# 24 filler products of loaded weights between TensorE's steps, and a new merge of the local streams with the 16-head attention

### What is the reference?

```python
x = L0_attn_x                                   # (16, 256, 128) float32
xn = _layernorm(x)
s = _L0_attn_ref(xn, ...)                       # 16 heads of 8, keys and values from a latent of 32
g = _silu(_L0_ffn_ref(xn, ...))                 # 2 layers: local attention (8 heads of 64, window 64) and a gated MLP
x = x + s * g
xn = _layernorm(x)
s = _L1_attn_ref(xn, ...)                       # Mamba-2
g = _silu(_L1_ffn_ref(xn, ...))                 # 8 experts, 2 per sequence
x = x + s * g

def _layer(x, wqkv, qs, ksc, wo, lg, lb, w1, b1, w2, b2):   # in _L0_ffn_ref, twice
    h = shift_token(x)
    q, k, v = jnp.split(h @ wqkv, 3, axis=-1)
    ...
    q, k = rotary_xpos(l2norm(q) * qs, l2norm(k) * ksc)
    o = local_attention(q, k, v)
    x = x + o @ wo
    h = _layernorm(shift_token(x)) * lg + lb
    a, g = jnp.split(h @ w1 + b1, 2, axis=-1)
    return x + (a * jax.nn.gelu(g)) @ w2 + b2
```

### Which lines change?

24 steps of a new kind, "warm" (letter "w" in MERGE), are merged in. In each, PE multiplies 128 columns of the first projection's weights with that weight tile's 256 columns, into the bank that PE's next bank step will fill; the result is overwritten and read by nobody. Before it PE waits for the weights and for the bank to be free. Nothing is counted up: the bank stays the next one. The string MERGE, the order of the three streams, is another one as well.

```diff
+NWARM = 24
 MERGE = (
-    "110a01a10a10a110a10a1a01a1010a101a010a110001010a11a0110a0110a10a011010101a010a01010a1010a0a0a0a10a0a"
-    "0110c101"
+    "ww0w1a1w01wa010aaw01a00wa11w01011ww1a10wa0a101a10101a0w1010a11wa0w1w01a010a10w1a0a11w001ww10a010a0ww"
+    "01a10100a101a00a10a10awc1w010w01"
 )
...
-ORDER = [("first_x",)] + side_by_side(_0=local_steps(0), _1=local_steps(1), _a=A_STEPS, _c=[("c_weights",)])
+ORDER = [("first_x",)] + side_by_side(_0=local_steps(0), _1=local_steps(1), _a=A_STEPS, _c=[("c_weights",)],
+                                      _w=[("warm", i) for i in range(NWARM)])
...
+        def next_bank():
+
+            n = len(work_place)
+            return WORK[n % NBANK], (work_read[n % NBANK], n // NBANK)
...
+            def warm_step(i):
+
+                t, free = next_bank()
+                pe.wait_ge(weights("fqk0_0"), 16)
+                pe.wait_ge(*free)
+                mm(t[:, 0:SEQ], wt("fqk0_0")[:, 0:128], wt("fqk0_0"), start=True, stop=True)
...
             steps = {
+                "warm": warm_step,
```

More of the change, by code:

```diff
@@ L863, in _ @@
             steps = {
-                "first_x": first_x, "keep_x": keep_x, "c_weights": c_weights, "f_proj": f_proj, "f_norms": f_norms,
+                "warm": warm_step, "first_x": first_x, "keep_x": keep_x, "c_weights": c_weights, "f_proj": f_proj, "f_norms": f_norms,
                 "f_v": f_v, "f_att": f_att, "f_wo": f_wo, "f_ln": f_ln, "f_mlp": f_mlp, "a_proj": a_proj,
```

### What does the profiler show before the change?

The page is one execution under the profiler, slowest core; times in us unless marked ns, Lnnn a source line. Parts: engine busy times, 40 slices in busy tenths (PEclk is TensorE's granted clock), DMA queues, the critical chain, the costliest instruction groups (busy, mean ns, idle before and its releaser), DMA issues.

```text
span 226.4 us, 4211 instructions; the slowest of 8 cores (217.5 to 226.4 us)
## 1 busy us (share of the span) xinstructions
PE 195.2 (86%) x1452; PEld 124.7 (55%) x1452; DVE 147.5 (65%) x429; ACT 124.1 (55%) x289; POOL 47.0 (21%) x53
## 2 busy tenths in 40 slices
PE   6899999596997979999976778699996899998952
PEld 2545556264765666765543554576583454573642
DVE  2794557976286656886877455344566349989973
ACT  3257133434378548567258839655486454983370
POOL 2046400212133100034425211350000000034300
PEclk9999679955579999999999999699999699999988
DMA  6942799420000000113310200000000000000001
GB/s 135 279 191 91 155 301 329 149 49 0 6 0 0 4 0 0 74 45 119 94 71 26 46 3 3 0 3 1 3 1 0 0 0 0 3 0 1 1 3 46
DMA packets 5157, 12.63 MB, mean 56 GB/s; under 512 B 880, under 2 KB 1424, under 8 KB 4880
## 3 DMA queue, kind: packets, MB, share of 16 engines
q1 hardware_dynamic: 5136, 12.36, 18.0%
HBM read 6.82 MB, written 0.26 MB: 31 GB/s over the span
## 4 chain that ended last, share of the span: by engine, by line
PE 53%; DVE 29%; issue 7%; ACT 4%; DMA 4%; SPq 1%; DVEq 1%; POOL 1%; ACTq 0%
PE bank L480 6%; DVE MS L1281 5%; PE quad L622 4%; PE bank L541 4%; PE bank L568 3%; DVE heads L1571 3%; PE bank L465 3%; DMA MS<-tables 3%; PE bank L498 3%; PE bank L659 2%; DVE sines L1248 2%; DVE QK L1247 2%; PE bank L422 2%; PE quad L644 2%; DVE Q L1507 2%
## 5 line engine op out<-in xcount | busy, mean ns | idle before, releaser
L1621 POOL TENSOR_TENSOR QK<-QK,swapped 128x512 f32<-128x512 f32 x16 | 20.2, 1267 | 66.3 <-DMA swapped<-sines 66.3
L986 ACT ACTIVATE MS<-MS,fnm 128x128 f32<-128x128 f32 x64 | 24.9, 389 | 14.7 <-DVE fnm L1289 13.9
L1647 POOL TENSOR_TENSOR MS<-MS,frs 128x512 f32<-128x512 f32 x16 | 16.6, 1039 | 45.4 <-DVE frs L1292 45.4
L1281 DVE CUSTOM_DVE_ANT_0 MS<-bank,W,qn 128x128 f32<-128x128 f32 x64 | 18.6, 348 | 10.3 <-PE bank L480 8.5
L1378 DVE TENSOR_REDUCE nmax<-quad 128x4 f32<-128x1024 f32 x16 | 18.8, 1218 | 1.7 <-PE quad L622 1.5
L948 ACT ACTIVATE squares<-bank 128x512 f32<-128x512 f32 x16 | 9.6, 598 | 17.8 <-DVE sines L1248 17.8
L1059 ACT ACTIVATE PT<-quad 128x1024 f32<-128x1024 f32 x16 | 15.4, 1017 | 4.7 <-PE quad L644 4.0
L480 PE MATMUL bank<-QK 64*64 64x64 f32 (+2 forms) x256 | 15.8, 301 | 1.9 <-DVEq L1288 1.0
L498 PE MATMUL bank<-W,MS 128*128 128x128 f32 x64 | 11.9, 316 | 6.0 <-DVEq L1288 5.7
L1247 DVE TENSOR_TENSOR QK<-bank,rope 128x512 f32<-128x512 f32 x16 | 11.0, 688 | 8.2 <-PE bank L423 7.4
L480 PEld LDWEIGHTS bank<-QK 64*64 64x64 f32 (+1 forms) x256 | 11.5, 167 | 7.4 <-issue 5.0
(11 more groups left out here) (215 smaller groups left out, 417.5 us busy)
## 6 DMA issues: line engine op xcount, KB each, us to landing
swapped<-sines SPq DMA_DIRECT2D x32, 128.0 KB, 2.1
W<-w SPq DMA_DIRECT2D x1, 1562.0 KB, 16.8
W<-w SPq DMA_DIRECT2D x1, 1561.5 KB, 12.2
V<-V SPq DMA_DIRECT2D x8, 128.0 KB, 2.4
W<-w SPq DMA_DIRECT2D x1, 793.5 KB, 7.0
W<-w SPq DMA_DIRECT2D x1, 594.5 KB, 10.2
W<-w SPq DMA_DIRECT2D x1, 544.0 KB, 9.1
W<-w SPq DMA_DIRECT2D x2, 256.0 KB, 6.1
```

Of the source, the lines that this page charges most:

```text
L986: m = A(P, P, ACT.Exp, bias=pair_rows(fnm, b, s)[:, i:i + 1], accum_out=pair_rows(fsum, b, s)[:, i:i + 1])
L1281: dve.tensor_tensor_reduce(pair(MS, b, s)[:, c], t[:, a:a + 128], wt("band")[:, i % 2 * 128:i % 2 * 128 + 128], qn[:, 2 * b + i % 2, h:h + ...
L1621: gp.tensor_tensor(QK[:, p, :, tokens(b)], QK[:, p, :, tokens(b)], swapped[:, b, k % NSIN, :, :], ALU.add)\
L1647: gp.tensor_tensor(P, P, pair_rows(frs, b, s - 1).unsqueeze(2).to_broadcast([128, 4, 128]), ALU.mult)\
```

### How fast was the old version?

| | |
|---|---|
| time, median of 3 | 228.24 us (228.09 to 228.99) |
| profiled execution | 228.27 us |
| its span on the slowest core (core 1) | 226.4 us |
| spans of the 8 cores | 217.5 to 226.4 us |
| mean granted clock of PE, core 1 | 0.915 |
| PE busy | 195.2 us (86%) |
| DVE busy | 147.5 us (65%) |
| ACT busy | 124.1 us (55%) |
| POOL busy | 47.0 us (21%) |

### What happened to the run time?

Change in run time: -3.2%.

| | before | after |
|---|---|---|
| time, median | 228.17 us (228.02 to 228.99) | 220.87 us (220.58 to 220.99) |
| ratio, after to before | | 0.968 (95% interval 0.966 to 0.970) |
| profiled execution | 228.27 us | 220.79 us |
| its span, slowest core | 226.4 us (core 1) | 219.0 us (core 4) |
| PE busy | 195.2 us (86%) | 196.1 us (90%) |

The kernel became faster by 7.3 us, where 2.9 us were forecast. From the page of the profile after: the sum of each engine, and the rows of the 40 slices (of 5.48 us now) that answer to those shown of before.

What follows compares the result with a forecast made beforehand. TensorE was taken to set the pace from the first projections to the last layer norm. The sum was 228.2 - 8.9 (clock) + 6.0 (fillers paid) = 225.3 us, range 218.5 to 233.5.

Steps and rivals of the forecast that it cites:

- The clock returns 8.9 us: First projections to last layer norm: held TensorE clock gives 8.9 us, core 1's 226.4 against core 2's 217.5.
- 6.0 us of the fillers are paid: Of 24 x 0.43 = 10.3 us of added products, about 6 us lengthen the kernel.
- the merge is worth nothing: Both streams reach attention together: more work for PE at once, but joint softmax waits; taken as nothing.
- It runs inside PE's idle time where there is some: A filler's bank is mostly awaited by the next bank step too; paid in full only without idle time.
- 26.4 us at the lower level: PE at 1.2 GHz for 6.0 us in 20 to 30 us and 20.4 us in 40 to 70 us.
- The rival, 234 us because the clock falls all the same and the fillers are paid: VectorE waits near 43 and 54 us too long, or 20:30 fall with PE busy; 234 us; slower given 0.35.

### Why was the prediction wrong?

The prediction said: the fillers hold TensorE's clock, which returns 8.9 us; 6.0 of their 10.3 us are paid; the new merge is worth nothing; sum 225.3 us, range 218.5 to 233.5. The time is 220.87 us, inside the range, and the direction is right, but the gain of 7.3 us is two and a half times the 2.9 us forecast.

**The main cause of the gain** is the granted clock. A filler is one of the 24 added products that nobody reads. The sixteen that stand behind the first local attention scores of the new merge keep TensorE's clock at 2.4 GHz for longer, where it fell to 1.2 GHz without them. With these sixteen alone the kernel takes 219.0 us (218.6 to 219.7). Take their products away and keep all else (8 columns for 256, same places, same waits, same weight loads), and it takes 229.5 us (224.2 to 230.0), and the mean clock of the median core is 0.923 instead of 0.966. The median core is the median over all cores of all executions of a kernel. On it the whole change is worth 7.6 us (225.1 to 217.5): the new merge alone gives 2.2 us (222.9), the fillers in it 5.4.

**The clock returns 8.9 us: right in size, in part by luck.** Half of the time at the lower level went from 18.1 to 8.8 us on the median core, so at most 9.3 us. But the 8.9 us were the difference between two cores of the kernel before, taken over whole, and part of what came back lies where the prediction did not look (see below, where the clock comes back). The Trainium skill (TensorE: Matmul & The Clock Gate, Terms) puts the penalty of time at a lower clock at that time multiplied by one minus the ratio of the levels, half of it here. The trace agrees roughly: by their spans and clocks, cores 1 and 2 of the profiled execution before were at the lower level for 38.5 and 16.1 us, which by that rule is worth 11.2 us, and their spans differ by 8.9 us, 2.3 us less.

**6.0 us of the fillers are paid, and the merge is worth nothing: this step failed, in both terms.** The rest of the median core's span, with that half taken off, rose by 2.2 us only (207.3 to 209.5). The new merge alone lowers it by 2.1 us (205.2), and the fillers then add 4.3 us (209.5), not 6.0. The terms as measured are 228.2 - 9.3 - 2.1 + 4.3 = 221.1 us, against 220.9 timed. In the time, the merge alone hardly shows: three of its four executions took 229.2 to 229.6 us and one 225.3, beside 228.5 before. Its cores lose the clock at different places, and the slowest one sets the time.

**"It runs inside PE's idle time where there is some": not for every filler.** A filler waits for the bank that PE fills next, which need not be what PE's next step waits for. With the old merge and the fillers after the same number of steps, three waits for the softmax of 8.1 us together stand *ahead* of a filler. Behind two of these fillers come score products of the 16-head attention, which need no such bank; in the kernel before they stood behind 2.48 us of idle time and none, now behind 3.70 and 2.62. The span less half of the time at the lower level rises by 9.5 us (207.3 to 216.8), and the kernel takes 238.2 us. In the changed kernel no filler waits for the softmax. This is a link between the two halves of the change; the prediction priced each by itself.

**Where the clock comes back.** The prediction counted 26.4 us at the lower level, in 20 to 30 and 40 to 70 us, and put eight fillers ahead of the first local scores. Up to 43 us nothing comes back. The fall behind 20 us is still there on four of eight cores (3.4 us at the lower level before and 3.5 after; these and the next such figures are twice the length of the stretch, times one minus its granted clock, as the median of the eight cores of each profiled execution), and the first eight fillers only cost: the median core takes 222.9 us with the new merge and no fillers, and 226.2 us with these eight alone. Without them, with the other sixteen alone, the kernel takes 219.0 us, less than the change. Between 43 and 80 us the time at the lower level goes from 20.7 to 6.7 us, and 7.4 us of that is the merge's doing, which alone leaves 13.3. The prediction left out the falls from 118 us on: 7.2 us at the lower level before, 10.1 with the new merge alone, none with the change. The last nine fillers remove them: with only the seven fillers before them in the new merge, 17.3 us are at the lower level there, and adding the nine, 3.9 us of products, makes the median core 7.1 us shorter. Some 4 us at the end of the span stay at the lower level before and after.

**The rival, 234 us because the clock falls all the same and the fillers are paid,** did not come in the changed kernel, though both of its grounds were partly right: the fall that came with PE busy, behind 20 us, stayed on four cores, and one of 6.8 us near 50 us is left around a wait of 3.2 us. With the first eight fillers alone it did come in kind, at 230.1 us. The old merge with fillers went above it, 238.2 us, but by longer waits: its clock rose from 0.919 to 0.935.

What stays open: why the clock falls ahead of 43 us on some cores and not on others, and whether the last nine fillers would do alone; neither was tried. Nor was the old merge with fillers put inside its own waits, so how much of the new merge's worth lies in its places for fillers is not known.

### What carries over to other kernels?

Here fillers paid where they ran inside a wait of TensorE behind which the clock would have fallen (ahead of the last layer norm's products, 1.87 us of idle time became 0.17 and 0.40), and cost where TensorE was busy anyway (eight fillers, 3.4 us of products, made the median core 3.3 us longer). So read in the timeline, for each place, whether the idle time stands ahead of the filler or would stand behind it. A filler's destination should be free before the wait begins; if it waits for something that the next step does not need, it lengthens the path by more than its own time, as the 3.70 us in place of 2.48 show. Moving steps moves the waits, so fillers must be placed anew with every new order, and counted over the whole program, not only where the longest stretch at the lower clock lies: seven fillers at that stretch were worth 0.5 us, and nine more behind them 7.1.

### What did the runs show of the hardware that was not expected?

- The clock fell with no idle time right before it. On core 1 of the kernel before it was granted 1.00 up to 24 us and 0.51 in the two us behind, while PE is busy without a break from 16 us on; it last ran products with 33 rows of 128 (eight instructions from 20.87 us). With the first eight fillers among the steps up to 43 us the fall was still there on four of the eight cores of the changed kernel.

```profile
20.87 4.08 PE L596 MATMUL quad<-s_out,W 33*128 33x512 f32 x8
...
22.00:24.00 2.00, 2.00 (x6) 0.79 (x6) 2.00 (x5) 0.77 (x2) 0.00 (x0) 1.00 0.41 158
24.00:26.00 2.00, 2.00 (x8) 1.49 (x7) 1.16 (x2) 0.00 (x0) 1.83 (x2) 0.51 0.81 133
```

- Weight loads alone did not hold the clock here: 16 fillers with full 128x128 loads and 8 columns left it at 0.923, as against 0.966 with 256 columns and 0.918 with no fillers.
- The same program on eight cores got different clocks in one execution (0.915 on core 1, 0.963 on core 2 before), and their spans were 8.9 us apart (226.4 and 217.5). The time is that of the slowest core: in the four executions of the change it lay 1.6 us above the median core (219.1 and 217.5 us), and with sixteen fillers of 8 columns, even in the fastest of nine executions, 2.8 us above that execution's median core (222.4 and 219.6).
